# A mixture-of-experts block on one core: the upper result rows added by accumulating DMAs from GpSimd

**Profile.** How to read it: one execution, slowest core, us unless ns; L and a number is a source line. 1 busy time by engine, 2 the same in 40 slices (tenths; PEclk the granted TensorE clock), 3 DMA queues, 4 the chain that set the end, 5 groups by cost and what they waited for, 6 DMA issues and landing times.

```text
span 150.2 us, 2708 instructions
## 1 busy us (share of the span) xinstructions
PE 109.2 (73%) x751; PEld 88.7 (59%) x751; DVE 83.0 (55%) x347; ACT 55.6 (37%) x145; POOL 87.9 (59%) x123
## 2 busy tenths in 40 slices
PE   6897799999999997634993999999799696000000
PEld 2277698989999896523341789679669485000000
DVE  0489798686877868455501277557455560601551
ACT  3060577785966747035000522542451431000000
POOL 4580634386776777757750047777777777777000
PEclk9999999999999999965599999999999999755555
DMA  1699991314334151435317833652562611119466
GB/s 38 207 235 361 355 269 33 107 57 149 113 84 148 38 161 40 141 108 160 97 54 188 293 118 77 210 177 64 190 172 71 197 37 37 48 50 299 106 251 240
DMA packets 16658, 21.69 MB, mean 144 GB/s; under 512 B 2560, under 2 KB 11290, under 8 KB 16518
## 3 DMA queue, kind: packets, MB, share of 16 engines
q1 hardware_dynamic: 13478, 15.71, 34.7%
q0 software_dynamic: 2304, 4.27, 8.7%
q10 hardware_dynamic: 864, 1.57, 3.0%
HBM read 10.32 MB, written 11.75 MB: 147 GB/s over the span
## 4 chain that ended last, share of the span: by engine, by line
issue 31%; POOL 27%; DMA 12%; PE 11%; DVE 10%; POOLq 3%; ACT 1%; SPq 1%; DVEq 1%
POOL slots L463 12%; POOL chosen L532 9%; DMA chosen<-result,dst 4%; PE outp L1108 3%; PE gu L1097 3%; DMA picked<-chosen 3%; DMA xs<-slots 2%; POOL rstd L450 2%; DMA x_all<-in_L_attn_x_dram 2%; DMA slots<-rows,slot_i 2%; POOL rstd L410 1%; DVE prod L770 1%; POOLq L67 1%; PE outp L977 1%; PE turned L1089 1%
## 5 line engine op out<-in xcount | busy, mean ns | idle before, releaser
L532 POOL DMA_INDIRECT chosen<-result,dst x40 | 39.0, 975 | 22.6 <-DVE result L910 12.6
L463 POOL DMA_INDIRECT slots<-rows,slot_i x32 | 31.6, 988 | 15.1 <-issue 11.6
L641 ACT ACTIVATE hidden<-gu,b1T 128x256 f32<-128x256 f32 (+1 forms) x32 | 16.5, 528 | 37.3 <-PE gu L1097 36.2
L1108 PE MATMUL outp<-we_sb,hidden 128*128 128x128 f32 x160 | 19.5, 276 | 0.0
L1108 PEld LDWEIGHTS outp<-we_sb,hidden 128*128 128x128 f32 x160 | 18.8, 192 | 0.6
L1097 PE MATMUL gu<-xsT,we_sb 128*128 128x256 f32 (+1 forms) x64 | 18.6, 434 | 0.0
L889 DVE COPY xsT<-turned 128x256 f32<-128x256 f32 (+1 forms) x16 | 7.2, 486 | 18.9 <-PE turned L1089 18.9
L967 PE MATMUL gu<-xnT_high,w_high 128*128 128x256 f32 x56 | 17.4, 310 | 0.0
L977 PE MATMUL outp<-w_sb,prod 128*128 128x128 f32 x128 | 16.1, 279 | 0.0
L968 PE MATMUL gu<-xnT_rest,w_high 128*128 128x256 f32 x56 | 15.8, 282 | 0.0
L969 PE MATMUL gu<-xnT_high,w_rest 128*128 128x256 f32 x56 | 15.8, 282 | 0.0
(11 more groups left out here) (132 smaller groups left out, 178.2 us busy)
## 6 DMA issues: line engine op xcount, KB each, us to landing
slots<-blank SPq DMA_DIRECT2D x1, 2640.0 KB, 9.6
xs<-slots SPq DMA_DIRECT2D x7, 330.0 KB, 3.1
rows_kept<-rows SPq DMA_DIRECT2D x8, 264.0 KB, 2.2
we_sb<-in_L_ffn_w_dram SPq DMA_DIRECT2D x16, 128.0 KB
x_rows<-x_all SPq DMA_DIRECT2D x16, 64.0 KB
x_own<-x_rows SPq DMA_DIRECT2D x1, 1024.0 KB, 7.0
w_sb<-in_L_attn_w_dram SPq DMA_DIRECT2D x3, 256.0 KB, 3.6
x_all<-in_L_attn_x_dram SPq DMA_DIRECT2D x4, 160.0 KB, 3.8
```

The lines of the kernel that those rows point to most:

```text
L463: pool.indirect_dma_start(slots, bass.IndirectOffsetOnAxis(ap=slot_i[:, c, n:n + 1], axis=0), rows[:, c % NR, m, k, :], None, bounds_check ...
L532: pool.indirect_dma_start(chosen, bass.IndirectOffsetOnAxis(ap=dst[:, q, j:j + 1], axis=0), result[:, q, j, :], None, bounds_check=T * TOP ...
L641: act.activation(hidden[:, f, lo:hi], hid_ps[:, 2 * n + f, 0:hi - lo], ACT.Gelu, bias=b1T[:, bass.ds(NEF * e + f, 1)]).then_inc(hid_ready, 1)
L1108: mm = pe.matmul(eo_ps[:, n, j - lo, :], hidden[:, f, j * P:(j + 1) * P], we2_sb[:, q, f, :], start=(f == 0), stop=(f == NEF - 1))
```

**Timings so far.**

| what | value |
|---|---|
| time, median of 3 runs (lowest to highest) | 152.34 us (150.89 to 154.36) |
| time of the profiled execution | 152.14 us |
| its span in the profile | 150.2 us |
| mean granted clock of TensorE | 0.898 of full speed |
| busy: TensorE, VectorE, ScalarE, GpSimd | 73%, 55%, 37%, 59% of the span |
| DMA, software queue (GpSimd) | 2304 packets, 4.27 MB, 8.7% of the 16 engines' span |
| DMA, hardware queues (SyncE, ScalarE) | 13478 and 864 packets, 15.71 and 1.57 MB, 34.7% and 3.0% |

**Task.**

```python
x = x + fast_weight_attention(_layernorm(x))      # (4, 512, 128) f32, this gives x1
xf = _layernorm(x).reshape(-1, d)                 # 2048 tokens of 128
...
topk_p, topk_i = jax.lax.top_k(probs, 2)          # two experts of 8 for each token
...
eo = jnp.einsum('ecf,efd->ecd', h, w2) + b2[:, None, :]
...
out = jnp.zeros_like(xf).at[st].add(eo_flat[slot] * w)   # two weighted rows for each token
x = x + out.reshape(b, s, d)                      # output = x1 + lower row + upper row
```

**Patch.** The loads of the upper half into `picked[:, 1]` and VectorE's four final additions are gone. GpSimd, after its last scatter and once all of the last expert's rows have landed, issues four DMAs that read the upper half of `chosen` and add it to `based_on` in SBUF, each once VectorE has made that piece of `based_on`. The stores wait for these DMAs and read `based_on`.

```diff
         def store_out(eng, n):
             lo, hi = PIECES[n]
-            eng.wait_ge(final_ready, n + 1)
-            eng.dma_start(out_own[:, lo:hi, :], final[:, lo:hi, :]).then_inc(out_stored, 16)
+            eng.wait_ge(upper_added[n], 16)
+            eng.dma_start(out_own[:, lo:hi, :], based_on[:, lo:hi, :]).then_inc(out_stored, 16)
...
-        def take_upper(eng, n):
-            if n < 2:
-                eng.wait_ge(result_sent[1], 16 * NJ * (E // 2))
-            lo, hi = PIECES[n]
-            eng.dma_start(picked[:, 1, lo:hi, :], by_order[1][:, lo:hi, :]).then_inc(upper_loaded[n], 16)
...
             take_lower(sp, 0)
             take_lower(sp, 2)
-            take_upper(sp, 0)
-            take_upper(sp, 2)
             store_out(sp, 0)
             store_out(sp, 2)
...
             by_expert(send)(pool, E)
 
+            pool.wait_ge(result_sent[1], 16 * NJ * (E // 2))
+            for n, (lo, hi) in enumerate(PIECES):
+                pool.wait_ge(based_ready, n + 1)
+                pool.dma_start(based_on[:, lo:hi, :], by_order[1][:, lo:hi, :], accum_op=ALU.add)\
+                    .then_inc(upper_added[n], 16)
...
             take_lower(act, 1)
             take_lower(act, 3)
-            take_upper(act, 1)
-            take_upper(act, 3)
             store_out(act, 1)
             store_out(act, 3)
...
-            for n, (lo, hi) in enumerate(PIECES):
-                dve.wait_ge(upper_loaded[n], 16)
-                dve.wait_ge(based_ready, n + 1)
-                dve.tensor_tensor(final[:, lo:hi], based_on[:, lo:hi], picked[:, 1, lo:hi], ALU.add)\
-                    .then_inc(final_ready, 1)
```

More of the change, by code:

```diff
@@ L170, in block_kernel @@
         x1_own = sb("x1_own", [P, NT, P])
-        picked = sb("picked", [P, TOP, NT, P])
+        picked = sb("picked", [P, NT, P])
         based_on = sb("based_on", [P, NT, P])
-        final = sb("final", [P, NT, P])
         gu = ps("gu", [P, 2, NF, CT])
@@ L237, in block_kernel @@
         lower_loaded = [sem(f"lower_loaded{m}") for m in range(len(PIECES))]
-        upper_loaded = [sem(f"upper_loaded{m}") for m in range(len(PIECES))]
-        based_ready, final_ready, out_stored = sem("based_ready"), sem("final_ready"), sem("out_stored")
+        upper_added = [sem(f"upper_added{m}") for m in range(len(PIECES))]
+        based_ready, out_stored = sem("based_ready"), sem("out_stored")
         def by_expert(step):
@@ L286, in take_lower @@
             lo, hi = PIECES[n]
-            eng.dma_start(picked[:, 0, lo:hi, :], by_order[0][:, lo:hi, :]).then_inc(lower_loaded[n], 16)
-        def take_upper(eng, n):
-            if n < 2:
-                eng.wait_ge(result_sent[1], 16 * NJ * (E // 2))
-            lo, hi = PIECES[n]
-            eng.dma_start(picked[:, 1, lo:hi, :], by_order[1][:, lo:hi, :]).then_inc(upper_loaded[n], 16)
+            eng.dma_start(picked[:, lo:hi, :], by_order[0][:, lo:hi, :]).then_inc(lower_loaded[n], 16)
         def store_out(eng, n):
             lo, hi = PIECES[n]
-            eng.wait_ge(final_ready, n + 1)
-            eng.dma_start(out_own[:, lo:hi, :], final[:, lo:hi, :]).then_inc(out_stored, 16)
+            eng.wait_ge(upper_added[n], 16)
+            eng.dma_start(out_own[:, lo:hi, :], based_on[:, lo:hi, :]).then_inc(out_stored, 16)
         block = ctx.enter_context(nc.Block())
@@ L922, in _ @@
                 dve.wait_ge(lower_loaded[n], 16)
-                dve.tensor_tensor(based_on[:, lo:hi], picked[:, 0, lo:hi], x1_own[:, lo:hi], ALU.add)\
+                dve.tensor_tensor(based_on[:, lo:hi], picked[:, lo:hi], x1_own[:, lo:hi], ALU.add)\
                     .then_inc(based_ready, 1)
-            for n, (lo, hi) in enumerate(PIECES):
-                dve.wait_ge(upper_loaded[n], 16)
-                dve.wait_ge(based_ready, n + 1)
-                dve.tensor_tensor(final[:, lo:hi], based_on[:, lo:hi], picked[:, 1, lo:hi], ALU.add)\
-                    .then_inc(final_ready, 1)
         @block.tensor
```

**After the run.** Change in run time: +3.0%.

| | before | after |
|---|---|---|
| time, median of 4 runs each (lowest to highest) | 152.12 us (150.89 to 154.36) | 156.26 us (155.06 to 157.26) |
| ratio to before, 95% interval | | 1.0297 [1.0178, 1.0415] |
| profiled execution: time, span | 152.14 us, 150.2 us | 155.06 us, 153.4 us |
| mean granted clock of TensorE | 0.898 | 0.888 |

A second measurement of the same pair, on another occasion, gave 1.0307 [1.0235, 1.0378], which is clear of 2%. The ratios compare executions in the chip's usual fast state only, so one run of before (154.36 us) that was in a slower state is in the median but not in the ratio. TensorE has no work behind the last scatter in either kernel, so its clock has no part in what follows.

What follows compares the result with a forecast made beforehand. Bound by the 9.8 us after the last scatter: issues to 145.6, landing near 148.1, store 2.9 more, span 151.1 us, 0.9 later. With weight on half-rate adding, 1.5 us over before's median: 153.8 us, range 151.0 to 157.5.

Steps and rivals of the forecast that it cites:

- the prediction's sum: End of the kernel: issues, landing and store end the span near 151.1 us, about 0.9 us later than before.
- What the kernel is bound by there: Behind the last scatter's landing: only these 9.8 us count, holding load, additions, and the last store's issue and landing.
- Removed additions: End of the kernel: 2.5 us of VectorE work goes, only part of it exposed because additions follow landing pieces.
- Serial issue on GpSimd: After the last scatter: four issues at the scatters' 1.28 us spacing, from 140.4 to near 145.6 us.
- Landing of the last piece: After the last issue: the 192 KB piece lands 2.0 to 3.0 us later, near 148.1 us.
- The slower case: End of the kernel: DMA additions at half rate or 2 us issues, near 156.5 us; slower by over 2%: 0.33.
- half rate: Adding transfers at half the plain rate: pieces queue behind one another, another 2 to 4 us on top.

**Why the prediction's sum fell short, and its range held.**

Three terms are used here. The tail is the stretch from the landing of GpSimd's last scatter to the end of the span. Engine time is the time that the packets of a transfer took on each of the 16 DMA engines. The upper half is the 1 MB of result rows that is added last.

**What the kernel is bound by there.** The prediction said that only the stretch behind the last scatter's landing changes and that the loads, additions and stores in it set the end. That held: the tail went from 9.8 to 14.0 us, and it returned to 9.7 us when GpSimd's four DMAs stayed but no longer added.

**Removed additions.** It said that of VectorE's 2.5 us only a part was exposed, since the additions follow the pieces. That held. With the upper half loaded by GpSimd and added by VectorE the kernel took 151.4 us, with plain copies by GpSimd and no addition at all 150.7 us. The additions were worth about 0.7 us by these medians and 0.5 us by the tails, not much more than the noise of the two.

**Serial issue on GpSimd.** It charged 1.28 us for each of four issues, 5.2 us in all, taken from the spacing of the scatters. This was mis-sized. Four plain copies were issued in 2.24 us and the four adding ones in 3.70 us. Nor did the issue set the end: with GpSimd issuing the plain loads of the kernel before, the ratio to before was 0.998 [0.994, 1.002], and with adding the DMA engines were already 98% busy while GpSimd was still issuing.

**Landing of the last piece.** This is the step that failed. The prediction estimated that the last piece lands 2.0 to 3.0 us after the end of its issue, which put it 7.7 us after the last scatter's landing. The last issue ended at 139.66 + 3.70 = 143.36 us and the piece was there at 150.06 us, 6.7 us later and 10.7 us after the last scatter's landing. The estimate was scaled from a 64 KB scatter that has the engines nearly to itself; 1 MB of adding fills them instead, and the last piece stands behind the others. The shorter issue hid 1.2 us of this error.

**The main cause.** In this kernel the DMA engines needed almost twice the time for a byte that they added: 6.4 us on each of 16 engines for the upper half, against 3.4 us for the same half loaded or copied, whether through the hardware queues or GpSimd's. They were 98% busy at 165 GB/s; the plain loads of before kept them 90% busy at 285 GB/s. With the four DMAs as plain copies that overwrite the sum, everything else in the program unaltered, the kernel took 150.7 us in place of 156.4 us. With three eighths of the bytes added and the rest copied it took 152.1 us, with 4.7 us of engine time: 1.4 of the 5.7 us came back, less than the bytes' share. With all bytes added in runs twice as long, by two DMAs issued in 1.90 us and with half the packets, the engine time stayed at 6.1 us, so most of it isn't a price for packets or issues. That kernel took 155.1 us against 152.4 us of before; its tail was 12.1 us, 1.9 us shorter than with four adding DMAs, and how much of this comes from the longer runs and how much from stores that start later stays open.

The extra 3.0 us of engine time lies on the path, because the stores need the sum. In the traces the last piece lands 10.7 us after the last scatter with adding and 6.3 us with plain copies, 4.4 us apart, and behind it both need 3.4 us more. Of the 4.4 us the adding's own engine time is 3.0 us. The stores that share the engines before the last piece has landed take 0.66 x 3.1 = 2.0 us of engine time with adding and 0.8 us with plain copies, which would make up most of the rest; that last part is bookkeeping and was not isolated. How the DMA spends the extra time isn't visible in the trace. The Trainium skill, page "DMA: Bandwidth & Descriptors", section "Rules for kernel authors", says that an accumulating DMA reads its destination and writes it later; a second read for each byte would fit the factor of 1.9, but no run here shows the read itself.

**The slower case.** The prediction named, as the strongest way to slower, additions at half rate or issues of 2 us each, with a time near 156.5 us, and gave slower by over 2% a chance of 0.33, against 0.60 for within 2%. The less likely outcome came, through the rate and not through slow issues, at 156.26 us. That the time comes so near is partly luck: the prediction gave no working for the 2 to 4 us that it charged for half rate. The forecast, 153.8 us, stood 1.5 us above before, 0.9 us from the sum and about 0.6 us for this risk; the measured growth was 4.1 us. So the direction and the range held, and the sum did not.

**What to carry to other kernels.**

An accumulating DMA isn't a free addition: before putting one on the last stretch of a kernel, charge its bytes about twice on the DMA engines (6.4 for 3.4 us a megabyte here) and compare this with the part of the VectorE addition that is really exposed (about 0.7 us here). When the DMA share is near full and the bytes per second are low (98% at 165 GB/s here, 90% at 285 GB/s with plain loads of the same bytes), the engines spend more time on each byte; then look at what kind of transfer it is before blaming the issuer or the waits. Size a new transfer by rate and queue, not by the latency of one small transfer that runs alone.

**What was unexpected of the hardware.**

GpSimd issued plain copies of 320 and 192 KB in 0.55 to 0.60 us each, faster than one indirect scatter of 64 KB (0.97 us). Of the adding DMAs of the same size each record lasts 0.98 to 1.93 us; the records overlap, and the four took 3.70 us together. The plain copies went out in 288 packets and the adding ones, like the loads through the hardware queues, in 576; the engine time was 3.4 us with 288 or 576 packets when nothing was added. These are the rows of the four issues with plain copies, and then in the changed kernel (min/median/max ns, first and last start):

```profile
L532 POOL DMA_DIRECT2D based_on<-chosen x4: 546/560/597, 139.6 to 141.3; - x4
```

```profile
L532 POOL DMA_DIRECT2D based_on<-chosen x4: 979/1428/1930, 139.7 to 141.4; - x4
```
